# A transformer's second expert FFN: its scattered rows summed in four tables instead of kept in six

**Profile.** The page is one execution under the profiler, slowest core; times in us unless marked ns, Lnnn a source line. Parts: engine busy times, 40 slices in busy tenths (PEclk is TensorE's granted clock), DMA queues, the critical chain, the costliest instruction groups (busy, mean ns, idle before and its releaser), DMA issues.

```text
span 406.5 us, 5244 instructions
## 1 busy us (share of the span) xinstructions
PE 288.7 (71%) x1471; PEld 215.6 (53%) x1471; DVE 256.2 (63%) x758; ACT 168.1 (41%) x368; POOL 211.2 (52%) x238
## 2 busy tenths in 40 slices
PE   0899975610689999429899396584769899999600
PEld 0444423310579888126466164463648799988500
DVE  4499997570244443175786978787535696656466
ACT  1500003530254644515636534311337688887500
POOL 2577751037523465510511077767775677778840
PEclk9999997655599999958966868889689999999955
DMA  7556699703377651589989212225459855898698
GB/s 239 160 138 178 173 288 302 231 28 109 119 196 208 215 173 45 155 263 326 317 237 364 98 66 99 105 88 174 153 174 313 252 156 166 240 278 262 177 372 293
DMA packets 66062, 80.56 MB, mean 198 GB/s; under 512 B 7643, under 2 KB 55061, under 8 KB 66035
## 3 DMA queue, kind: packets, MB, share of 16 engines
q1 hardware_dynamic: 56547, 62.45, 52.3%
q0 software_dynamic: 7296, 16.93, 12.1%
q10 hardware_dynamic: 2192, 0.86, 0.8%
HBM read 43.70 MB, written 38.01 MB: 201 GB/s over the span
## 4 chain that ended last, share of the span: by engine, by line
PE 46%; DMA 14%; DVE 13%; POOL 13%; issue 8%; ACT 4%; POOLq 1%; SPq 1%; ACTq 0%; DVEq 0%
POOL rows_s L689 10%; PE banks L1824 7%; DMA y_s<-y_sb,place 6%; PE banks L1672 4%; PE banks L1673 4%; PE banks L1674 4%; DMA rowbuf<-rows_s 4%; PE banks L1653 4%; PE banks L1654 3%; PE banks L1655 3%; PE banks L1791 3%; PE banks L1682 2%; POOL y_s L727 2%; PE banks L1919 2%; DMA pre_own<-y_s 1%
## 5 line engine op out<-in xcount | busy, mean ns | idle before, releaser
L727 POOL DMA_INDIRECT y_s<-y_sb,place x88 | 90.3, 1026 | 47.5 <-ACT y_sb L858 23.8
L689 POOL DMA_INDIRECT rows_s<-staged,slot_i x64 | 63.9, 999 | 57.4 <-DVE staged L1169 39.0
L1672 PE MATMUL banks<-xT_hi,w_hi 128*128 128x224 f32 (+1 forms) x192 | 63.5, 331 | 3.6 <-DVE w_lo L1407 3.3
L1673 PE MATMUL banks<-xT_lo,w_hi 128*128 128x224 f32 (+1 forms) x192 | 56.5, 294 | 0.0
L1674 PE MATMUL banks<-xT_hi,w_lo 128*128 128x224 f32 (+1 forms) x192 | 56.5, 294 | 0.0
L1791 PE MATMUL banks<-ident,rowbuf 112*128 112x112 f32 (+1 forms) x176 | 24.8, 269 | 31.2 <-DMA rowbuf<-rows_s 26.3
L1824 PE MATMUL banks<-down_raw,hid 128*104 128x256 f32 (+1 forms) x176 | 45.0, 387 | 1.6 <-DVE hid L1427 1.6
L1672 PEld LDWEIGHTS banks<-xT_hi,w_hi 128*128 128x128 f32 x192 | 38.4, 200 | 9.4 <-DVE w_lo L1407 6.4
L766 ACT ACTIVATE h_sb<-x_sb,shift,rstd 128x256 f32<-128x256 f32 x22 | 11.7, 590 | 68.4 <-DVE shift L1028 68.3
L858 ACT ACTIVATE y_sb<-banks,meta 112x256 f32<-112x256 f32 (+1 forms) x88 | 36.3, 471 | 8.8 <-PE banks L1824 8.4
L844 ACT ACTIVATE xT_hi<-banks 128x448 fp32r<-128x448 f32 (+1 forms) x40 | 22.9, 573 | 39.3 <-PE banks L1791 37.8
(11 more groups left out here) (241 smaller groups left out, 596.2 us busy)
## 6 DMA issues: line engine op xcount, KB each, us to landing
rows_s<-empty SPq DMA_DIRECT2D x5, 2730.0 KB
up_raw<-in_up SPq DMA_DIRECT2D x38, 256.0 KB, 4.8
rowbuf<-rows_s SPq DMA_DIRECT2D x32, 227.5 KB, 3.0
down_raw<-in_down SPq DMA_DIRECT2D x38, 128.0 KB, 4.6
rows_s<-empty SPq DMA_DIRECT2D x7, 633.8 KB
rowbuf<-rows_s SPq DMA_DIRECT2D x8, 316.9 KB
toep<-filt_s SPq DMA_DIRECT2D x16, 128.0 KB, 3.1
h_sb<-y_s SPq DMA_DIRECT2D x4, 512.0 KB, 5.1
```

The source lines that it names most:

```text
L689: nc.gpsimd.indirect_dma_start(out=rows_s, out_offset=bass.IndirectOffsetOnAxis(ap=slot_i[:, k, b:b + 1], axis=0), in_=staged[:, b, k % BU ...
L727: nc.gpsimd.indirect_dma_start(out=y_s[n], out_offset=bass.IndirectOffsetOnAxis(ap=place[slot][0:TILE[n], t:t + 1], axis=0), in_=y_sb[slot ...
L1672: nc.tensor.matmul(out, wh, xh, start=start, stop=False)
L1673: nc.tensor.matmul(out, wh, xl, start=False, stop=False)
```

**Starting point.**

| | before |
|---|---|
| median of 3 runs | 408.92 us |
| profiled execution | 408.66 us, span 406.5 us |
| TensorE busy | 288.7 us (71%); 25.00 of the 25 us from 330 to 355 us |
| GpSimd busy | 211.2 us (52%) |
| scatters of y, both FFNs | 88, of 1026 ns mean |
| DMA share of 16 engines, 330 to 355 us | 0.66 |
| the same, 355 to 370 us | 0.92 |
| the same, 381 to 395 us | 1.03, with TensorE busy for 1.57 us |

**Task.**

```python
def _L1_ffn_ref(x, gate_w, w11, w33, w22, sw1, sw2, sw3):
    ...
    xf = x.reshape(-1, DIM)                      # 1024 x 256
    w, idx = _gate(xf, gate_w)                   # 1024 x 6 weights and expert numbers
    c = jnp.zeros((T, E), xf.dtype).at[jnp.arange(T)[:, None], idx].add(w)
    g = jnp.einsum('td,eid->tei', xf, w11)       # E = 32, INTER = 128
    u = jnp.einsum('td,eid->tei', xf, w33)
    act = jax.nn.silu(g) * u
    y = jnp.einsum('tei,te,edi->td', act, c, w22)
    shared = jax.nn.silu(xf @ sw1.T) * (xf @ sw3.T) @ sw2.T
    return (y + shared).reshape(x.shape)
...
x = x + _L1_ffn_ref(_layernorm(x, axis=-1), ...)
```

**Modification.** The second FFN's y goes into four tables of 1,024 rows, sums_s0 to sums_s3, which are filled with zeros by four DMAs before. Chunk c is scattered into table c modulo 4, at the token's number, and the scatter adds to what is there (compute_op add). A table is read once, when the last chunk of its slot has landed: four loads and four rounds of adds in place of six. The row number staged with each row is the token alone; for that a table of row numbers and six copies from it are dropped, and GpSimd rewrites one column of `staged` once. The first FFN keeps its two tables.

```diff
+SUMS = 4
+YS = (TOPK[0], SUMS)
...
-        y_in = [h_sb[:], yT_rows] + [staged[:, :, k, 0:D] for k in range(BUFS)]\
-            + [pre_own[:].rearrange("p e w -> p (e w)")[:, 0:B * D].rearrange("p (b d) -> p b d", d=D)]
+        y_in = [h_sb[:], yT_rows] + [staged[:, :, k, 0:D] for k in range(SUMS - 2)]
...
-        PARTS = ((2, 4), (2, 2, 2, 2, 4, 4))
+        PARTS = ((2, 4), (2, 2, 2, 4))
...
+                    for table in sums_s:
+                        sp.dma_start(table.rearrange("(b p) d -> p b d", p=P),
+                                     empty[:, 0:D].unsqueeze(1).to_broadcast([P, B, D])).then_inc(sums_init, 16)
...
-                                     y_s[n][k * TOK + w * i * P:k * TOK + (w * i + w) * P]
+                                     (sums_s[k] if n else y0_s[k * TOK:(k + 1) * TOK])[w * i * P:(w * i + w) * P]
...
-                per_turn = 4 // upe
-                early = TOPK[n] - per_turn
-
                 turns = run_steps(sp, n, step)
-                if early:
-                    for slot in range(per_turn):
-                        sp.wait_ge(f.sent[slot], 16 * TILES[n] * (turns - 1))
-                    for k in range(early):
-                        load_y(k)
-                for slot in range(per_turn):
+                for slot in range(4 // upe):
                     sp.wait_ge(f.sent[slot], 16 * TILES[n] * turns)
-                    load_y(early + slot)
+                    load_y(slot)
...
+                    pool.wait_ge(rows_sent[1], 16 * B)
+                    nc.gpsimd.iota(staged[:, :, 1, D + 1].bitcast(i32), pattern=[[P, B]], base=0,
+                                   channel_multiplier=1).then_inc(pool_made, 1)
+                    pool.wait_ge(pool_made, POOL_CONSTS + 1)
...
+                if n == 1:
+                    pool.wait_ge(sums_init, 16 * SUMS)
...
-                        nc.gpsimd.indirect_dma_start(
-                            out=y_s[n], out_offset=bass.IndirectOffsetOnAxis(ap=place[slot][0:TILE[n], t:t + 1], axis=0),
-                            in_=y_sb[slot][0:TILE[n], t, :], in_offset=None, bounds_check=TOPK[n] * TOK - 1,
-                            oob_is_err=False).then_inc(f.sent[slot], 16)
+                        to = bass.IndirectOffsetOnAxis(ap=place[slot][0:TILE[n], t:t + 1], axis=0)
+                        rows = y_sb[slot][0:TILE[n], t, :]
+                        if n == 0:
+                            ins = nc.gpsimd.indirect_dma_start(out=y0_s, out_offset=to, in_=rows, in_offset=None,
+                                                               bounds_check=TOPK[n] * TOK - 1, oob_is_err=False)
+                        else:
+                            ins = nc.gpsimd.indirect_dma_start(out=sums_s[slot], out_offset=to, in_=rows, in_offset=None,
+                                                               bounds_check=TOK - 1, oob_is_err=False,
+                                                               compute_op=ALU.add)
+                        ins.then_inc(f.sent[slot], 16)
...
-                    link(nc.vector.tensor_copy(staged[:, bs, k - BUFS, D + 1].bitcast(i32), ids[:, k - BUFS, bs]))
...
-                last_k = TOPK[n] - 1
-                for k in range(TOPK[n]):
+                last_k = YS[n] - 1
+                for k in range(YS[n]):
```

More of the change, by code:

```diff
@@ L50, in build @@
 def build(nc, x_d, ctx_d, ctxr_d, filt_d, skip_d, wr_d, up0_d, down0_d, theta_d, theta_b_d, phi_d, phi_b_d, g_d, g_b_d,
-          gamma_d, beta_d, outw_d, outb_d, gate_d, up1_d, down1_d, out_d, filt_s, rows_s, y0_s, y1_s):
+          gamma_d, beta_d, outw_d, outb_d, gate_d, up1_d, down1_d, out_d, filt_s, rows_s, y0_s, *sums_s):
     f32, f32r, i32 = mybir.dt.float32, mybir.dt.float32r, mybir.dt.int32
@@ L142, in build @@
         jump = sb("jump", [P, E1])
-        ids = sb("ids", [P, TOPK1 - BUFS, B], i32)
         experts_i = [sb(f"experts_i{i}", [1, MAXC[1]], i32) for i in range(2)]
@@ L250, in build @@
         s_u_copied = sem("s_u_copied")
-        rows_init = sem("rows_init")
+        rows_init, sums_init = sem("rows_init"), sem("sums_init")
         logits_done, act_gate_in, act_gate_out = sem("logits_done"), sem("act_gate_in"), sem("act_gate_out")
-        y_in_done = [[sem(f"y_in_done{k}_{i}") for i in range(4 if k else 2)] for k in range(3)]
+        y_in_done = [[sem(f"y_in_done{k}_{i}") for i in range(2 if k == 2 else 4)] for k in range(3)]
         y_in_used = sem("y_in_used")
@@ L286, in build @@
         block = stack.enter_context(nc.Block())
-        up_d, down_d, y_s = [up0_d, up1_d], [down0_d, down1_d], [y0_s, y1_s]
+        up_d, down_d = [up0_d, up1_d], [down0_d, down1_d]
         MAXT = [MAXC[n] * UPE[n] // 4 for n in range(2)]
@@ L418, in y_loaded @@
         def y_loaded(n, k, i):
-            return 16 * sum(1 for m in range(n + 1) for j in range(k % 3, (k if m == n else TOPK[m] - 1) + 1, 3)
+            return 16 * sum(1 for m in range(n + 1) for j in range(k % 3, (k if m == n else YS[m] - 1) + 1, 3)
                             if i < PARTS[m][j])
@@ L672, in _ @@
                                    channel_multiplier=0, allow_small_or_imprecise_dtypes=True)
-            nc.gpsimd.iota(ids[:], pattern=[[TOK, TOPK1 - BUFS], [P, B]], base=BUFS * TOK, channel_multiplier=1)
-            nc.gpsimd.iota(staged[:, :, :, D + 1].bitcast(i32), pattern=[[P, B], [TOK, BUFS]], base=0,
-                           channel_multiplier=1)
+            for k in range(BUFS):
+                nc.gpsimd.iota(staged[:, :, k, D + 1].bitcast(i32), pattern=[[P, B]], base=k * TOK if k < TOPK[0] else 0,
+                               channel_multiplier=1)
             nc.gpsimd.memset(staged[:, :, :, D + 2:ROW], 0.0)
@@ L2045 @@
         ("filt_s", (HEADS, KPAD)), ("rows_s", (ROW0[1] + MAXC[1] * CHUNK[1], ROW)),
-        ("y0_s", (TOPK[0] * TOK, D)), ("y1_s", (TOPK[1] * TOK, D)))]
+        ("y0_s", (TOPK[0] * TOK, D)), *((f"sums_s{i}", (TOK, D)) for i in range(SUMS)))]
     build(nc, *ins, out, *scratch)
```

**Effect.** Run time went up by 6.6%.

The kernel after takes 435.94 us (median of 10 runs, 431.65 to 439.48) against 408.77 us for the kernel before (10 runs, 406.33 to 413.66). The ratio is 1.066, 95% interval 1.061 to 1.071: slower, and above the range of 403 to 428 us. The two profiled executions span 406.5 and 431.9 us; the difference of 25.4 us is what the traces have to explain.

The account below looks back on a forecast made before the run. The prediction took TensorE to bound the second FFN's chunk loop, with DMA queues overflowing once scatters add: 408.9 us, less 3 for the tail, plus 8 for the loop, gave 414 us, range 403 to 428.

Parts of the forecast that it names:

- TensorE full, GpSimd and the landings close behind: Second FFN's chunk loop: TensorE takes 2.59 us per chunk, GpSimd's two scatters 2.49; landings, 3.7 us in the median, already delay VectorE.
- The price of the sum: Chunk loop: reading rows before writing doubles scatters' DMA time, overfilling queues by 0.44 us per chunk; 8 us for the loop.
- the 1.17 that the prediction added up: DMA share between 355 and 370 us if a sum doubles scatter time: 0.92 + 0.65/2.59, so past one.
- The GpSimd danger: Chunk loop: descriptors for a sum hold GpSimd 1.1 us instead of 0.943, making a chunk 2.8 us; 7 us more.
- A landing onto a wait that has no slack: VectorE's copy of destinations, four chunks later: the scatter's landing grows onto its wait; counted within the loop's 8 us.
- Three microseconds from the tail: Behind the loop: two of six 1 MB loads and adds removed, 2 MB less in the queues, 3 us saved.
- Zero fill and row numbers off the path: 4 MB of zeros written before the DMA queues' quiet stretch in second attention, and routing's six row-number copies removed: nothing counted.
- The sum of terms: Whole kernel: 408.9 - 3 for the tail + 8 for the loop = 414 us.

**Why the prediction was wrong.**

**The main cause.** The sum makes each indirect scatter hold GpSimd 1.46 us instead of 0.94 us. With two scatters per chunk and 0.30 us behind each, GpSimd needs 3.52 us per chunk, where TensorE, which set the pace before, needs 2.59 us. GpSimd becomes the bottleneck of the second FFN, and the scatters take 113.5 us from first to last instead of 89.1. Without the addition, with all else of the change kept, the kernel took 408.8 us; with plain scatters and a small GpSimd operation behind each that holds it at least as long (1.90 us in the mean from one scatter's start to the next, where the sum has 1.80), 438.2 us; with the addition on the six old tables, 436.2 us. The kernel after took 435.9.

**TensorE full, GpSimd and the landings close behind: right.** GpSimd's need of 2.49 us per chunk, beside TensorE's 2.59, was read correctly, and this is what made the hold decisive: 0.05 us more per scatter was all the room that there was.

**The price of the sum was put on the wrong resource: the step that failed.** The prediction let the sum double the DMA engines' time for a scatter, and took 8 us for the loop from queues that overflow. In that sum GpSimd's hold stayed at 0.943 us, without a reason given. It measured 1.462 us, and the loop lost 24.4 us. The DMA engines' time did grow, by even more than a doubling: 31 us of all 16 over 64 scatters, 0.49 us each on top of 0.32. But it was not what the loop waited for. With the addition kept and one of the two scatters per chunk left out, the DMA share was 0.82 from 330 to 355 us, the landing 4.8 us, and TensorE still busy for 25.00 of 25 us; from 355 to 381 us, at the same DMA share of 0.95 as in the kernel after, it ran 196 matmul entries for 140. That kernel took 406.5 us. With plain scatters and 7.3 MB of other traffic, a DMA share of 0.96 left TensorE busy for 24.83 of 26 us, and the kernel took 412.8 us, 4.0 more than without that traffic. So a share of the DMA engines that comes near one or above it, like the 1.17 that the prediction added up, did not give the time of this loop.

**The GpSimd danger was named and mis-sized.** That a sum holds GpSimd longer was there as a side case, with 1.1 us per scatter and 7 us for the loop. It is the main case, with 1.46 us. The side case's own working with that figure, 3.52 - 2.59 = 0.93 us per chunk over 32 chunks, gives 30 us; the traces show 24.4. From first to last scatter there are 63 steps, and 63 x 1.76 = 110.9 of the 113.5 us are GpSimd's now, and of the 19.5 us that it was idle before these scatters 16.5 were its own issue. Before, 31.5 chunks of 2.59 us were 81.6 of 89.1 us, so that 7.5 us went to other waits, most of which GpSimd's work now covers. Packets rose with the hold: 7,296 for 152 scatters are 48 each, and the 64 with a sum have 128 each. The Trainium skill, DMA: Bandwidth & Descriptors, section "SWDGE vs HWDGE vs iDMA", says that software on GpSimd computes such descriptors and that an accumulating DMA can be issued from there alone. The traces are in line with the first, in that hold and packets rose together; the second no run here tried. The same page's section "Anatomy of one DMA" calls descriptor generation small and says that many can be emitted before it shows; here the addition lengthened the hold by 0.52 us per scatter and the kernel by 27 us, and the measurement decides. That making the extra packets is what lengthens the hold was not varied by itself, and stays an inference.

**"A landing onto a wait that has no slack": right in form, wrong in cause.** VectorE's copy of the row numbers did wait 41.6 us instead of 17.9. But what made it wait was that the scatters were issued later, and not how long they took to land: with plain scatters and a small GpSimd operation behind each, the median landing was 2.6 us after issue, and the waits were the same 41.6 us.

**Three microseconds from the tail: they did not come.** Behind the last scatter the kernel before needed 17.0 us, the one after 16.1, and the kernel after with the addition alone taken out 16.8 (406.8 less 390.0). Two of six loads are gone, and with them the early start. The kernel before started its first two loads at 380.63 us, with the last chunks still in work; with four tables the first load waits for the last chunk of its table. Loads issued first by the kernel before, then by the four tables without the addition:

```profile
380.63 0.98 SPq L578 DMA_DIRECT2D h_sb<-y_s  x2
...
384.70 0.99 SPq L583 DMA_DIRECT2D h_sb<-sums_s  x2
```

Stretches of the kernel before, then of the four tables without the addition (columns: stretch, its length, busy us with instructions of TensorE's matmuls, its weight loads, VectorE, ScalarE, GpSimd; granted clock, DMA share, GB/s):

```profile
380.00:385.00 5.00, 2.57 (x14) 1.59 (x12) 0.46 (x2) 2.17 (x6) 4.06 (x7) 1.00 0.73 195
...
390.00:395.00 5.00, 0.00 (x0) 0.00 (x0) 3.54 (x4) 0.00 (x0) 0.85 (x1) 0.50 1.08 371
```

```profile
380.00:385.00 5.00, 4.35 (x26) 3.23 (x24) 0.92 (x4) 2.85 (x8) 4.05 (x7) 1.00 0.19 59
...
390.00:395.00 5.00, 0.00 (x0) 0.00 (x0) 2.05 (x3) 0.00 (x0) 1.64 (x1) 0.50 0.67 205
```

The queues stand at 0.19 and 0.67 where they were at 0.73 and 1.08: less is moved in these stretches, and the end comes only 0.2 us sooner behind the last scatter. In the kernel after the chain of work that ended last still runs over the last landing, the last table's load and its add:

```profile
415.75 6.96 DMA sums_s<-y_sb,place
...
424.15 4.31 DMA staged<-sums_s
428.49 0.69 DVE x_sb L1480
```

The last load took 4.31 us where the kernel before had 5.87, so 1.6 us came of the term; the last landing took 6.96 us for 6.14 and cost 0.8 of them. The tail also depends on how the loop ends: with plain scatters and the small GpSimd operation behind each, 13.1 us were left behind the last scatter (433.1 less 420.0). What sets its length was not varied by itself.

**Zero fill and row numbers off the path: nearly right.** The first scatter starts 1.9 us later in the kernel after (302.3 for 300.4 us). But two other kernels with the same zero fill and row numbers started it at 300.5 and 300.2 us, so these parts do not by themselves delay it by 1.9 us. With the addition alone taken out, the first scatter was at 301.8 us and the kernel took 408.8 us, which costs nothing against the kernel before.

**The sum of terms.** 24.4 us between first and last scatter, 1.9 us before them, less 0.9 us behind: the 25.4 us between the two profiled executions (the medians differ by 27.2). Forecast were 8, 0 and -3.

**What to carry to other kernels.**

Before an engine that runs at 96% of the bottleneck's pace is given a new form of an instruction, price that form on the engine that issues it, not only on the queue that carries it: the margin here was 0.05 us per scatter and the sum asked for 0.52. Where GpSimd has time to spare, the longer hold need not cost anything: with one such scatter per chunk instead of two, TensorE was full. And count what is taken out of a tail by when it ran: here the first loads had run ahead of the tail's end, and without them (and without the addition) the tail was 16.8 us for 17.0. Look at when each load starts, not only at how many megabytes there are.

**What the runs showed of the hardware that was not expected.**

- An indirect scatter of 112 rows of 1 KB held GpSimd 0.943 us plain and 1.462 us with a sum, and had 48 and 128 packets in the software queue for the same bytes.
- From issue to landing a scatter with a sum took 4.2 us in the median, against 3.7 for the plain ones of the kernel before, which follow each other faster. Plain scatters at a pace near the sum's (1.90 us from start to start for 1.80) landed after 2.6 us. So the sum's landing is 1.6 us later than theirs, of which the longer hold, which lies within it, is 0.5. With one scatter with a sum per chunk it was 4.8 us.
- The DMA engines' time per scatter rose from 0.32 to 0.81 us of all 16 (the second worked out with the plain ones left at 0.32). A share of 0.95 over 26 us was not itself the limit: 0.96 in the kernel with extra copies went with TensorE busy for 24.83 of 26 us.
